# Transposed exponentials for the last query tile, compact projection weights in the constants' transfer, key slices on VectorE, and several heads per score product

**Profiler page.** The page is one execution under the profiler, slowest core; times in us unless marked ns, Lnnn a source line. Parts: engine busy times, 40 slices in busy tenths (PEclk is TensorE's granted clock), DMA queues, the critical chain, the costliest instruction groups (busy, mean ns, idle before and its releaser), DMA issues.

```text
span 136.4 us, 3089 instructions; the slowest of 8 cores (134.3 to 136.4 us)
## 1 busy us (share of the span) xinstructions
PE 128.4 (94%) x1000; PEld 103.7 (76%) x1000; DVE 92.5 (68%) x289; ACT 95.3 (70%) x227; POOL 73.6 (54%) x121
## 2 busy tenths in 40 slices
PE   6899999999999999999999999999999999997960
PEld 2458885474755368898599999999999999786940
DVE  3046999987996826978295788886575796364352
ACT  4177999987598779999796676563789591552540
POOL 7431788769395195089979748265726901011101
PEclk9999999999999999999999999999999999999999
DMA  3799956003793000000000000000000000000000
GB/s 81 187 212 254 330 135 193 34 5 109 139 270 122 0 0 0 5 0 0 0 0 7 0 2 5 0 0 0 0 5 0 2 5 0 0 2 5 0 19 19
DMA packets 4127, 7.32 MB, mean 54 GB/s; under 512 B 720, under 2 KB 1936, under 8 KB 4112
## 3 DMA queue, kind: packets, MB, share of 16 engines
q1 hardware_dynamic: 4112, 7.13, 19.1%
HBM read 7.00 MB, written 0.13 MB: 52 GB/s over the span
## 4 chain that ended last, share of the span: by engine, by line
PE 83%; issue 6%; DVE 3%; DMA 2%; POOL 1%; ACT 1%; POOLq 0%; SPq 0%; DVEq 0%; ACTq 0%
PE ps L708 12%; PE ps L710 11%; PE ps L709 11%; PE ps L768 9%; PE ps L794 8%; PE ps L807 7%; PE ps L738 4%; PE ps L757 3%; DMA wqk<-in_wqk 2%; PE ps L714 2%; PE ps L720 2%; PE ps L873 2%; PE ps L814 1%; PE ps L886 1%; PE ps L951 1%
## 5 line engine op out<-in xcount | busy, mean ns | idle before, releaser
L500 POOL TENSOR_TENSOR hid_lo<-hid,hid_hi 128x256 fp32r<-128x256 f32 x39 | 28.0, 741 | 14.8 <-ACT hid_hi L618 14.7
L1052 DVE TENSOR_REDUCE negmax<-ps 128x1 f32<-128x512 f32 (+3 forms) x48 | 25.6, 592 | 1.6 <-PE ps L768 1.3
L708 PE MATMUL ps<-x_hi,up_hi 128*128 128x256 f32 x88 | 25.6, 291 | 0.0
L557 ACT ACTIVATE work<-ps 128x512 f32<-128x512 f32 x40 | 22.3, 595 | 3.7 <-PE ps L794 3.2
L710 PE MATMUL ps<-x_hi,up_lo 128*128 128x256 f32 x88 | 24.7, 281 | 0.0
L709 PE MATMUL ps<-x_lo,up_hi 128*128 128x256 f32 x88 | 24.7, 280 | 0.0
L471 POOL TENSOR_TENSOR ln_root<-ln_var,power 128x1 f32<-128x1 f32 (+1 forms) x12 | 7.2, 603 | 30.0 <-DVE ln_var L1005 30.0
L610 ACT ACTIVATE tanh<-ps 128x256 f32<-128x256 f32 x44 | 16.7, 384 | 5.6 <-PE ps L710 4.7
L1135 DVE TENSOR_TENSOR hid<-tanh,ps 128x256 f32<-128x256 f32 x33 | 13.5, 418 | 7.4 <-ACT tanh L610 6.4
L768 PE MATMUL ps<-kstack,qstack 128*128 128x256 f32 (+2 forms) x64 | 18.1, 367 | 0.0
L618 ACT ACTIVATE hid_hi<-hid 128x256 fp32r<-128x256 f32 x39 | 15.4, 417 | 3.3 <-DVE hid L1135 1.9
(11 more groups left out here) (162 smaller groups left out, 270.5 us busy)
## 6 DMA issues: line engine op xcount, KB each, us to landing
raw<-in_down SPq DMA_DIRECT2D x4, 384.0 KB, 5.5
raw<-in_up SPq DMA_DIRECT2D x4, 384.0 KB, 5.8
raw<-in_up SPq DMA_DIRECT2D x4, 320.0 KB, 4.9
f<-in_f SPq DMA_DIRECT2D x2, 256.0 KB, 5.8
raw<-in_mask SPq DMA_DIRECT2D x1, 384.0 KB, 4.9
down_last<-in_down SPq DMA_DIRECT2D x1, 384.0 KB, 7.1
xT<-in_xT SPq DMA_DIRECT2D x2, 128.0 KB, 2.9
xres<-in_x SPq DMA_DIRECT2D x1, 256.0 KB, 4.6
```

What stands on the lines that cost most here:

```text
L500: gp.tensor_tensor(hid_lo[:, i % N_HID, :], hid[:, i % N_HID, :], hid_hi[:, i % N_HID, :].bitcast(FP32), ALU.subtract).then_inc(pool_hidlo, 1)
L557: sc.activation(work[:, n % NU, :], ps[:, EXACT_BANKS[n], :], ACT.Exp, scale=SCALE0).then_inc(act_exp, 1)
L708: mm(dst, hi, vhi, start=start, stop=False, skip_group_check=True)
L1052: ve.tensor_reduce(negmax[:, t, g0:g0 + hn, h], ps[:, MAX_BANKS[j], 0:hn * MAX_KEYS[t]].rearrange("p (g n) -> p g n", g=hn)[:, :, 0:(t + 1 ...
```

**Timings so far.**

- measured, median of 3: 137.63 us (137.28 to 138.5)
- the profiled execution: 138.11 us, its slowest core's span 136.4 us
- busy: TensorE: 128.4 us (94%), weight loads 103.7 us
- busy: VectorE, ScalarE, GpSimd: 92.5, 95.3, 73.6 us
- chain that ended last: TensorE 83%, issue 6%, VectorE 3%, DMA 2%
- dummy products of the tail (L720): x157, 10.2 us busy
- TensorE busy in 5.0 to 10.0 us, and 10.0 to 15.0 us: 4.85 and 5.00 us
- VectorE busy in 15 to 20, 20 to 25, 30 to 40 us: 5.00, 5.00 and 8.99 us
- TensorE busy in 55 to 110 us: 54.90 us

**Computes.**

```python
# layer 0 attention: 16 query heads of 8 in 4 groups g, 4 key heads h, causal
q = (x @ Wq + bq).reshape(b, n, 4, 4, 8); k = (x @ Wk + bk).reshape(b, n, 4, 8)
logits = where(causal, einsum('bghnd,bmhd->bghnm', q / sqrt(8), k), -1e10)
a = einsum('bghnm,bmhd->bghnd', softmax(logits), v) -> layernorm * ln_g + ln_b -> @ Wo + bo
x = layernorm(x + a)
x = layernorm(x + mixture(top 2 of 4 open experts, silu(x @ w1) * (x @ w3) @ w2))
# layer 1 attention: one head, causal
s = (x @ Wq) @ (x @ Wk).T
x = layernorm(x + softmax(where(causal, s, -inf) / 8) @ (x @ Wv))
h = x @ W1 + b1
x = layernorm(x + relu(h + phase * w_imag * sin(theta + 0.1 * h) * 0.1) @ W2 + b2)
```

**Patch.** The duplicated weights of the first projection (five blocks of 128 columns, in two transfers) are no longer loaded; the 160 distinct columns ride ahead of the constants in one transfer, which is issued first, and ScalarE spreads them into a zeroed tile with five copies. The four key slices of the first half are copied by VectorE instead of ScalarE. A score product of the maxima covers four heads of 128 keys in the first query tile and two heads of 256 in the second, in one instruction; there are 44 groups in place of 48. In slot 1 the scores are formed a second time with keys on the partitions, the negated maxima are added by a product of ones and a diagonal tile, and ScalarE writes the exponentials as the left operand of the values product, whose added column of ones gives the sum. VectorE rectifies the last block. The lists of steps and counts of dummy products are changed to suit.

```diff
-C_THETA, C_REAL, C_IMAG, C_FB1 = (NF * n for n in range(4))
-C_GATE = 4 * NF
+C_THETA, C_REAL, C_IMAG, C_FB1 = (NB * KV + NF * n for n in range(4))
+C_GATE = NB * KV + 4 * NF
...
-MAX_GROUPS = [(t, g, h, hn) for t, hn in ((t, (2, 2, 1, 1)[t]) for t in ORDER) for g in range(0, G, hn) for h in range(H)]
+MAX_GROUPS = [(t, g, h, hn) for t, hn in ((t, (4, 2, 1, 1)[t]) for t in ORDER) for g in range(G) for h in range(0, H, hn)]
...
-MAX_KEYS = [P * max(t + 1, 2) for t in range(NT)]
+MAX_KEYS = [P * (t + 1) for t in range(NT)]
...
-    stack_in:5 max_mask:0 max_scores:0 max_mask:1 max_scores:1 max_mask:2-3 max_scores:2 stack_in:6 max_scores:3
-    stack_in:7 max_mask:4-5 max_scores:4 max_mask:6 max_scores:5-6 max_mask:7 max_scores:7 max_mask:8 max_scores:8
...
+    stack_in:5 max_mask:0 max_scores:0 max_mask:1 stack_in:6 max_scores:1 stack_in:7 max_mask:2 max_scores:2
+    max_mask:3 max_scores:3 max_mask:4 max_scores:4 max_mask:5 max_scores:5 stack_in:8 max_mask:6 max_scores:6
+    stack_in:9 max_mask:7-8 max_rows:0 max_mask:9 max_scores:7 max_mask:10 max_scores:8-10 values_in:0 unit:0-1
...
-    y_turn:5 down:39 ffn_up:0 down:40-41 up:43 y_turn:6 down:42-47 ffn_down:0 keep:36 x2_turn:1 keep:11 queries1:1
-    masks1:1 keep:6 scores1:1 keep:19 values1:1 keep:4 probs1_turn:1 keep:9 attend1:1 keep:25 x3_turn:1 keep:5
-    ffn_up:1 keep:42 ffn_down:1
+    y_turn:5 down:39 ffn_up:0 down:40-41 up:43 y_turn:6 down:42-47 ffn_down:0 masks1:1 tail_masks:0 keep:24 x2_turn:1
+    keep:9 queries1:1 values1:1 keep:2 scores1:1 keep:4 tail_scores:0-1 keep:7 tail_peaks:0 keep:7 attend1:1 keep:42
+    x3_turn:1 keep:8 ffn_up:1 keep:54 ffn_down:1
...
-    low_part:5 weight_high:0 low_part:6 keys_out:4-5 weight_high:1-2 keys_out:6 first_part:0 low_part:7-9 rows_in:0
-    weight_high:3-4 exp:0 weight_high:5 exp:1 first_part:1 keys_out:7 exp:2-3 rows_in:1 weight_high:6 exp:4-5
+    low_part:5 weight_high:0 low_part:6 keys_out:0-1 weight_high:1-2 keys_out:2 first_part:0 low_part:7-9 rows_in:0
...
-    hidden_high:38 tanh_out:42 angle:0-1 yT_out:6 sine:0-1 tanh_out:43 rectify:0-1 x2T_out:1 load_exps:1 probs1:1
-    v1_out:1 load_sines:1 x3T_out:1 angle:2-3 sine:2-3 rectify:2-3
+    hidden_high:38 tanh_out:42 angle:0-1 yT_out:6 sine:0-1 tanh_out:43 rectify:0-1 x2T_out:1 v1_out:1 load_exps:1 tail_probs:0-1
+    load_sines:1 x3T_out:1 angle:2-3 sine:2-3 rectify:2-3
...
-    stack:0-4 maxima:0 stack:5 maxima:1-3 stack:6 maxima:4-10 stack:7-9 maxima:11-20 values_out:0 maxima:21-26
-    divide:0 maxima:27-35 divide:1 z_variance:0 maxima:36-38 z_out:0 maxima:39-43 residual:0 x1_out:0 maxima:44-47
+    stack:0 keys_in:0-3 stack:1-4 stack:5 maxima:0 maxima:1 stack:6 maxima:2 maxima:3 maxima:4 maxima:5 maxima:6 stack:7-9 maxima:7 maxima:8 maxima:9 maxima:10 maxima:11 maxima:12 maxima:13 maxima:14 maxima:15 maxima:16 values_out:0 maxima:17 maxima:18 maxima:19 maxima:20 maxima:21 maxima:22
...
-    x2_out:1 queries1_out:1 residual4:0 maxima1:1 own_rows:1 probs1_out:1 residual3:1 x3_out:1 wrap:2-3 activate:2-3
+    x2_out:1 queries1_out:1 residual4:0 maxima1:1 tail_peaks_out:0 own_rows:1 residual3:1 x3_out:1 wrap:2-3 activate:2-3 last_relu:0
...
+        wqk_parts = wqk[:].rearrange("p b (h n d) -> p b h n d", h=H, d=HD)[:, :, :, 0:3]
+        wqk_once = const[:, 0:NB * KV].rearrange("p (b h d) -> p b h d", b=NB, h=H)
...
+            sp.dma_start(const[:, 0:C_BV], const_d[:, 0:C_BV]).then_inc(in_const, 16)
             sp.dma_start(xT[:, 0:HALF], xT_d[:, 0:HALF]).then_inc(in_xT[0], 16)
-            sp.dma_start(wqk[:, 0:2], wqk_d[:, 0:2]).then_inc(in_wqk[0], 16)
-            sp.dma_start(const[:, 0:C_BV], const_d[:, 0:C_BV]).then_inc(in_const, 16)
-            sp.dma_start(wqk[:, 2:NB], wqk_d[:, 2:NB]).then_inc(in_wqk[1], 16)
             sp.dma_start(xT[:, HALF:S], xT_d[:, HALF:S]).then_inc(in_xT[1], 16)
...
-            def keys_out(i):
-                half, h = i // H, i % H
+            def keys_out(h):
                 if h == 0:
-                    act.wait_ge(dve_stack, half * NB + 1)
+                    act.wait_ge(dve_stack, NB + 1)
                     act.wait_ge(pool_const, 4)
                 rows = slice(HROWS * h, HROWS * (h + 1))
-                sc.activation(kstack[rows, h, half_rows(half)], zT[rows, half_rows(half)], ACT.Copy).then_inc(act_k, 1)
+                sc.activation(kstack[rows, h, HALF:S], zT[rows, HALF:S], ACT.Copy).then_inc(act_k, 1)
...
+            def tail_probs(half):
+                act.wait_ge(pe_sT, half + 1)
+                sc.activation(probT1[TAIL_SLOT][:, half_rows(half)], ps[:, T1_BANKS[half], 0:HALF], ACT.Exp).then_inc(act_pT, 1)
...
-                for f in (2 * pair, 2 * pair + 1):
+                for f in range(2 * pair, min(2 * pair + 2, LAST_RELU if n == 2 * SLOTS - 1 else NF)):
...
+            act.wait_ge(dve_const, 2)
+            for j in range(NB):
+                sc.activation(wqk_parts[:, j], wqk_once[:, j].unsqueeze(2).to_broadcast([P, H, 3, HD]), ACT.Copy).then_inc(act_wqk, 1)
             low_part(0)
             low_part(1)
-            for h in range(H):
-                keys_out(h)
...
-                bank = ps[:, MAX_BANKS[j], 0:hn * MAX_KEYS[t]].rearrange("p (g n) -> p g n", g=hn)
+                bank = ps[:, MAX_BANKS[j], 0:hn * MAX_KEYS[t]].rearrange("p (h n) -> p h n", h=hn)
                 mm(bank[:, :, t * P:(t + 1) * P], ident_h[:], future_h[:].unsqueeze(1).to_broadcast([P, hn, P]),
                    start=True, stop=False, skip_group_check=True)
             def max_scores(j):
-                t, g0, h, hn = MAX_GROUPS[j]
+                t, g, h0, hn = MAX_GROUPS[j]
                 half = t // HT
-                pe.wait_ge(act_k, half * H + h + 1)
-                pe.wait_ge(dve_stack, half * NB + g0 + hn + 1)
-                bank = ps[:, MAX_BANKS[j], 0:hn * MAX_KEYS[t]].rearrange("p (g n) -> p g n", g=hn)
-                for k in range(hn):
-                    last = mm(bank[:, k, :], qstack[:, g0 + k, cols(t)], kstack[:, h, 0:MAX_KEYS[t]], start=False,
-                              stop=True, skip_group_check=True)
-                last.then_inc(pe_max, 1)
+                pe.wait_ge((dve_k, act_k)[half], h0 + hn)
+                pe.wait_ge(dve_stack, half * NB + g + 2)
+                bank = ps[:, MAX_BANKS[j], 0:hn * MAX_KEYS[t]].rearrange("p (h n) -> p h n", h=hn)
+                mm(bank, qstack[:, g, cols(t)], kstack[:, h0:h0 + hn, 0:MAX_KEYS[t]], start=False, stop=True,
+                   skip_group_check=True).then_inc(pe_max, 1)
...
+            def tail_masks(_):
+                pe.wait_ge(dve_r3, 1)
+                pe.wait_ge(dve_act, 2)
+                first = sum(SLOT_KEYS[:TAIL_SLOT])
+                for k in range(NT):
+                    mm(ps[:, T1_BANKS[k // HT], cols(k % HT)], mask1_h[:, first + k * P:first + (k + 1) * P], ident_h[:],
+                       start=k % HT == 0, stop=False, skip_group_check=True)
+            def tail_scores(half):
+                pe.wait_ge(act_x2T, half + 1)
+                pe.wait_ge(dve_q1, SLOTS)
+                for k in range(half * HT, (half + 1) * HT):
+                    mm(ps[:, T1_BANKS[half], cols(k % HT)], x2T[:, cols(k)], q1[:, TAIL_SLOT, :], start=False, stop=False,
+                       skip_group_check=True)
+            def tail_peaks(_):
+                pe.wait_ge(pool_const, Z_ONES)
+                pe.wait_ge(dve_peak, 1)
+                for half in range(2):
+                    mm(ps[:, T1_BANKS[half], 0:HALF].rearrange("p (k q) -> p k q", k=HT), ones_r[:],
+                       peaks[:].unsqueeze(1).to_broadcast([P, HT, P]), start=False, stop=True,
+                       skip_group_check=True).then_inc(pe_sT, 1)
...
-                blocks = SLOT_KEYS[s] // P
+                blocks, tail = SLOT_KEYS[s] // P, s == TAIL_SLOT
+                if tail:
+                    pe.wait_ge(dve_ones, 1)
                 for k in range(blocks):
                     if k % (blocks // 2) == 0:
-                        pe.wait_ge(dve_pT, 2 * s + 1 + k // (blocks // 2))
-                    last = mm(ps[:, C1_BANKS[s], 0:D], probT1[s][:, cols(k)], v1[:, k, :], start=k == 0, stop=k == blocks - 1)
+                        pe.wait_ge(act_pT if tail else dve_pT, 1 + k // (blocks // 2))
+                    last = mm(ps[:, C1_BANKS[s], 0:D + tail], probT1[s][:, cols(k)], v1[:, k, 0:D + tail], start=k == 0,
+                              stop=k == blocks - 1)
...
+            def keys_in(h):
+                if h == 0:
+                    dve.wait_ge(dve_stack, 1)
+                    dve.wait_ge(pool_const, 4)
+                rows = slice(HROWS * h, HROWS * (h + 1))
+                ve.tensor_copy(kstack[rows, h, 0:HALF], zT[rows, 0:HALF]).then_inc(dve_k, 1)
...
-                ve.tensor_reduce(negmax[:, t, g0:g0 + hn, h],
-                                 ps[:, MAX_BANKS[j], 0:hn * MAX_KEYS[t]].rearrange("p (g n) -> p g n", g=hn)[:, :, 0:(t + 1) * P],
```

(78 more changed lines are left out.)

27 lines of the change are left out of this document (10 added, 17 removed).

**Outcome.** The kernel now needs 1.1% less time.

The changed kernel takes 136.37 us (median of 4 runs, 135.9 to 137.38) against 138.06 us for the kernel before in its 4 runs (137.28 to 138.5). The ratio is 0.9886, with a 95% interval of 0.9845 to 0.9928: 1.6 us faster. The profiled execution took 135.9 us.

What follows compares the result with a forecast made beforehand. The prediction took VectorE to limit the maxima in the start and TensorE's second scores the tail, the full middle only shifting. Gains of 0.9 + 0.1 + 0.3 = 1.3 us gave 136.3 us, range 134.8 to 137.5 us.

Steps and rivals of the forecast that it cites:

- The sum: Whole kernel: 0.9 + 0.1 + 0.3 = 1.3 us less, from 137.6 to 136.3 us.
- The start: Everything before the long middle where TensorE is full: about 0.9 us gained there was expected to reach the middle.
- the tail: End of the kernel: 0.1 us either way for the new values-product path, 0.3 us from splitting the last rectification.
- The first product, 0.3 us earlier: Start: fewer bytes ahead of the first projection take 0.3 us off; TensorE's sequence after it only shifts.
- The maxima, 0.65 us less work for VectorE: Start: VectorE is the limit; eight reductions of 421 ns become four of 680 ns, 0.65 us less.
- The key slices: Start: ScalarE loses 1.71 us of slices; VectorE makes four copies while it would have waited; no separate gain stated.
- the attention: Tail, from the maximum through the values product: second scores, dummies and a reciprocal offset the savings; 0.1 us either way.
- the rectification: Tail: the last rectification is split over two engines, one block of 0.32 us less.
- The other side: Maxima's chain swallows the start's gain; tail waits on second scores and dummies, some 0.7 us: 138.3 us; slower by over 1%: 0.08.

**Why the prediction came out right in its number and wrong in some of its reasons.**

**The main cause.** The new first transfers make most of the gain. Alone, in the kernel before, they bring the last slot forward by 1.04 us (115.76 to 114.72 us) and the ratio to 0.9938; with the old transfers put back the rest of the change keeps only 0.13 of its 1.31 us at that point, and the ratio is 0.9957. They act because ScalarE's list runs the start: it holds the low parts of the projections, the splits of the first expert weights, and the copy of the row maxima, in a fixed order. The transfers let it begin earlier (its first low part at 5.12 instead of 5.56 us, medians of the cores, with the transfers alone) and idle less (1.09 instead of 1.80 us up to the copy of the second tile's maxima). How it reaches the end is plain: from the second tile's maxima to the last slot it took 93.4 to 93.5 us in all eight kernels, so whatever the start wins arrives at the end.

**The sum: right, its closeness in part luck.** Forecast were 136.3 us and 1.3 us less; measured are 136.37 us and a ratio of 0.9886, which is 1.6 us. The gain was 0.3 us larger than forecast, and the kernel before came out at 138.06 instead of 137.63 us with its fourth run; the two offset each other. The start was too small in the sum (0.9 us against 1.3 us) and the tail a little too large (0.4 us against 0.3 us).

**The first product, 0.3 us earlier: right in the middle, too small at the slow cores.** The median over the cores went from 4.38 to 4.02 us, but on the core that the profile before showed it went from 5.15 to 3.98 us. I held that TensorE's sequence behind it only shifts. On that core it also got shorter: from the first projection to the first scores it took 6.56 us before and 4.37 us after, since its products ran at half rate until 9.5 us before and only until 3.9 us after (below). The slowest core sets the time, and the slowest wrote its first maxima at 17.57 us before and at 15.69 us after.

**The maxima, 0.65 us less work for VectorE: wrong.** The reductions did what was forecast (four of 679 ns for eight of 421 ns), but the step "in the maxima VectorE is the limit" failed. Before and after, on all eight cores, ScalarE took up the finished maxima of both tiles with at most 0.03 us of idle time: VectorE had them ready. With the old score groups put back the first tile's maxima moved by 0.09 us in the median, and the median core's span by 0.1 us. The groups help elsewhere: TensorE's new list brings a projection forward, and ScalarE stops waiting 0.43 us for it, on cores where the expert weights have landed in time; there it is 3.91 instead of 4.42 us from the weights to the copied maxima. I had read VectorE's full slices from 15 to 25 us as the limit of a stretch that begins before them.

**The weight loads: left out.** I counted the new transfers for the first product only. The expert weights behind them also land earlier, the first load at 10.12 instead of 11.25 us and the third at 12.90 instead of 14.12 us (medians of the cores). It is the number of transfers that lasts: with two tiny transfers put in ahead of them all loads stayed 0.5 us or more late, and the median core took 0.51 us more than with 240 KB put back in no more transfers, which delayed the first load by 0.60 us, the third by 0.07 us and the end by nothing that the runs show. So the start as a whole was mis-sized at 0.9 us and measured 1.3 us, by a mechanism that stands in the sum for a third of it.

**The key slices: right that they add next to nothing.** The sum gave them nothing beside the first product and the maxima. 1.7 us of ScalarE's time went, but beside the kernel with the transfers alone ScalarE idled 1.4 us more (2.52 against 1.09 us), waiting for projections and weights. Slices and groups together are worth the 0.27 us between the transfers alone and the whole change.

**The tail: right as a whole, its two parts mis-sized.** It was counted as 0.1 us for the attention, though that was called "either way", and 0.3 us for the rectification, 0.4 in all, and gave 0.3 us: 12.24 to 11.94 us from the last maximum to the last residual, nearly the same on all cores. The attention gave 0.17 us: the values product starts 0.34 us earlier after the maximum, and the reciprocal behind it takes 0.17 us back. As forecast, TensorE is the limit there: the second scores take 1.11 us and seven dummies 0.55 us between the first scores and the added maxima, and the diagonal tile was ready 0.3 us before these. The split rectification was over-sized: 0.14 us, not 0.32 us, because the last product's eight pieces then run back to back for 1.16 us, where before they took 1.30 us; that the last of them had waited for the rectification is inferred from these durations. The parts of the tail were read from the traces alone; no kernel undid one of them.

**The other side.** That VectorE's chain would swallow the start's gain did not happen; the offset from the first to the second tile's maxima stayed within 0.03 us (5.85 and 5.83 us). The longer run of dummies (from 125.79 us and 3.18 us long, so to 128.97 us) ended just where the last product began, at 128.92 us, and cost at most that 0.05 us.

**What to carry to other kernels.**

Where engines run fixed lists, look in the start for the list whose every item finds its inputs ready except for loads and the first products: its idle time adds to the end, and the engine that is full a little later need not be the limit. Ask at the hand-over who waited for whom: here ScalarE never waited for VectorE's maxima, so fewer reductions could not help. Each transfer ahead of the needed loads delayed all of them (two more cost 0.5 us at the end), while 240 KB in one of the transfers was made up for by the third load. So duplicated weights are better spread on the chip when an engine waits anyway, and above all transfers are better joined. Moving one item forward in such a list is a loss if it makes the list wait: here 0.6 us were won at one point of the list and the end came 0.9 us later. Taking an item out of the list gains nothing if the list then waits for its next input: 1.4 us of work became 1.4 us of idle time.

**What the runs showed of the hardware that I had not expected.**

The same projections run at two rates, and it differs from core to core. In the kernel before, core 1 had TensorE idle for 0.93 us ahead of the first one, and its parts followed one another at 0.43 us or more; half rate lasted until about 9.5 us; later parts follow at 0.215 us. Core 4 began at 4.02 us without a gap and was at the full rate from about 6 us. The granted clock as the profile's view prints it doesn't show this: windows of core 1 of the kernel before (duration, busy time of TensorE, weight loads, VectorE, ScalarE, GpSimd, granted clock, DMA share, GB/s):

```profile
5.00:7.00 2.00, 1.85 (x5) 1.33 (x6) 0.00 (x0) 0.55 (x1) 0.10 (x2) 1.00 1.00 173
```

The view reads 1.00 because it takes a stretch without a clock record as full. The trace's first clock record, at full clock, begins at 9.49 us on this core and at 5.97 us on core 4, just where the durations halve. That holds on all 64 cores of the eight traces: projections and dummies that follow one another without a gap are 0.40 us or more apart ahead of the first record and 0.32 us or less behind it. So the clock record can be trusted from its first entry on, and ahead of it the durations decide. The page "TensorE: Matmul & The Clock Gate" of the Trainium skill, section "Part 1: The HAM clock gate", has two levels, 1.2 and 2.4 GHz, the lower one as the default, and says that the number of products that run at it differs from run to run of one kernel. The trace agrees in the factor of two and in the spread: the full clock came between 3.8 and 10.3 us, and three of eight cores began their scores after 11.4 us before, and none did so after.

What TensorE did before tells part of it. On the 44 cores whose first projection began before 4.5 us, with at most 0.25 us of idle time behind the dummies, the full clock came by 7.1 us at the latest. On the 20 whose first projection began later, with 0.29 to 1.47 us of idle time, it came after 8.6 us in ten: three of eight cores before, three without the new transfers, one each in four other kernels, none in the whole change and none with the new transfers alone. Those ten wrote the first tile's maxima at 16.6 to 17.8 us. So in these traces late first transfers reach the slowest core twice, by the late product and by its rate.

A late start isn't enough for it. In the changed kernel with 240 KB more, core 7 began at 4.75 us and needed 2.07 us for the four parts; its full clock came at 9.19 us:

```profile
4.75 2.07 PE L748 MATMUL ps<-xT,wqk 128*128 128x256 f32 x4 [0.53 <-DMA xT<-in_xT]
```

while core 0 of the kernel with the old transfers put back began at 5.43 us, after a gap of 1.24 us, and needed 1.10 us: its full clock had come at 4.03 us, within the gap. Which core gets which is not explained by these runs. Single traces therefore differ by such chances, and the spans of all cores over all runs are the better witness for tenths of a microsecond: in the 24 runs of the kernel before on one chip the median core's span lay between 134.7 and 135.45 us.
